# A graph transformer block on one core: mixed tokens stay in SBUF, their input sum is added while segments settle, and combining runs over five groups

## What was changed

The tile X with the mixed tokens is allocated for the whole kernel. `mix` ends after its last layer: the load of x + xn, the sum and the store to DRAM are gone. In `settle`, x + xn comes in ten half pieces through two buffers and VectorE adds it, and then beta, to X piece by piece, ahead of the wait for the piece's gathered rows; TensorE sums the columns of each finished piece, and `settle` ends with the mean. In `combine_and_route` the bias and the mean are one shift, and centring, squares and their sum run over five groups of ten tiles; after the gain, each group is scaled, added to X and measured, ScalarE normalises tile by tile (VectorE did), and TensorE transposes and multiplies by the gate two tiles behind, with four buffers for the transposed tiles and no loops. `collect` adds onto X. The loads of the bias, gamma and beta vectors move to `settle`. Left out below are declarations of tiles and semaphores.

```diff
@@ -678,14 +674,6 @@
                 wait_apart(sp, wm_ready, seen(l + 1), passed_sp)
                 load_first(l + 1)
             layer(L - 1)
-            sp.wait_ge(kbias_ready, seen(L))
-            for b in range(2):
-                sp.wait_ge(kexp_ready[b], seen(L * uses[b]))
-                sp.wait_ge(down_in_psum[b], seen(L * uses[b]))
-            in_halves(sp, extra, dram["x_plus_xn"].rearrange("(t p) d -> p t d", p=P), x_loaded)
-            sp.wait_ge(out_ready, seen(1))
-            in_halves(sp, dram["mix_out"].rearrange("(t p) d -> p t d", p=P), X, mix_stored)
-            sp.wait_ge(mix_stored, seen(32))
 
         @block.gpsimd
         def _(pool):
...
@@ -932,9 +920,7 @@
                 dve.wait_ge(wb_loaded, seen((l + 1) * (16 * 4)))
                 written_out(l, NG, [(3, residual(6, down_in_psum, down_taken, b2, res2_done))], *edges(l, "feed"))
 
-            dve.wait_ge(x_loaded, seen(32))
             dve.wait_ge(res2_done, seen(L * NG * 2))
-            dve.tensor_tensor(X[:], X[:], extra, ALU.add).then_inc(out_ready, 1)
 
         @block.tensor
         def _(pe):
...
@@ -1230,8 +1216,10 @@
     PT = NT // PIECES
     with ExitStack() as ctx:
         k = Kit(nc, ctx, "set")
-        acc, own = keep["acc"], keep["self"]
-        rows = k.sb("rows", [P, NT, RW])
+        rows, own, X, vecs = keep["acc"], keep["self"], keep["X"], keep["vecs"]
+        XT = PT // 2
+        xs = k.sb("xs", [P, 2, XT, D])
+        ones = k.sb("ones", [P, P])
         ends = k.sb("ends", [P, RW])
         heads_in = k.sb("heads_in", [P, RW])
         carry = k.sb("carry", [P, RW])
...
@@ -1275,11 +1265,18 @@
                 sp.dma_start(tile[:], io["dst"].rearrange("(a p c) -> a p c", a=1, p=P)[:, :, c].broadcast_to([HEADS, P]),
                              allow_slow_non_contiguous=True).then_inc(n["links_loaded"], 16)
             in_halves(sp, own, dram["node_rows"].rearrange("(t p) w -> p t w", p=P), n["own_loaded"])
+            for i, name in enumerate(("L0_gnn_bias", "L0_gnn_gamma", "L0_gnn_beta")):
+                sp.dma_start(vecs[:, i, :], row(io[name], P)).then_inc(n["vecs_loaded"], 16)
+            for u in range(2 * PIECES):
+                if u >= 2:
+                    sp.wait_ge(n["xs_added"], seen(u - 1))
+                in_halves(sp, xs[:, u % 2], dram["x_plus_xn"].rearrange("(t p) d -> p t d", p=P)[:, u * XT:(u + 1) * XT, :], xs_loaded[u % 2])
             sp.wait_ge(n["own_loaded"], seen(32))
 
         @block.gpsimd
         def _(pool):
             pool.indirect_dma_start(heads_in[:], None, out, bass.IndirectOffsetOnAxis(ap=keep["end_i"][:, 0:1], axis=0)).then_inc(heads_gathered, 16)
+            pool.memset(ones[:], 1.0).then_inc(n["ones_ready"], 1)
             pool.memset(spread[:], 1.0).then_inc(n["spread_ready"], 1)
             pool.wait_ge(n["spread_ready"], seen(1))
             pool.affine_select(out=spread[:], in_=spread[:], compare_op=ALU.is_ge, fill=0.0, base=0,
...
@@ -1355,6 +1352,14 @@
                 def wide(ap):
                     return ap[:, part, :, None].broadcast_to([P, PT, HEADS, DH])
 
+                for u in (2 * i, 2 * i + 1):
+                    dve.wait_ge(xs_loaded[u % 2], seen(32 * (u // 2 + 1)))
+                    half = X[:, u * XT:(u + 1) * XT, :]
+                    tt(half, half, xs[:, u % 2], ALU.add).then_inc(n["xs_added"], 1)
+                if i == 0:
+                    dve.wait_ge(n["vecs_loaded"], seen(48))
+                dve.wait_ge(n["xs_added"], seen(2 * i + 2))
+                step(tt(X[:, part, :], X[:, part, :], vecs[:, 2:3, :].broadcast_to([P, PT, D]), ALU.add))
                 dve.wait_ge(gathered[i], 16 * PT)
                 r_top = rows[:, part, D + HEADS:]
                 link(tt(r_top, r_top, keep["empty"][:, part, None].broadcast_to([P, PT, HEADS]), ALU.add))
...
@@ -1371,8 +1376,10 @@
                     dve.wait_ge(n["own_loaded"], seen(32))
                 step(tt(by_head(rows[:, part, 0:D]), by_head(rows[:, part, 0:D]), wide(w[:, 0]), ALU.mult))
                 link(tt(by_head(own[:, part, 0:D]), by_head(own[:, part, 0:D]), wide(w[:, 1]), ALU.mult))
-                tt(acc[:, part, 0:D], rows[:, part, 0:D], own[:, part, 0:D], ALU.add).then_inc(n["acc_ready"], 1)
-            dve.wait_ge(n["acc_ready"], seen(PIECES))
+                c.after()
+                tt(rows[:, part, 0:D], rows[:, part, 0:D], own[:, part, 0:D], ALU.add).then_inc(n["acc_ready"], 1)
+            dve.wait_ge(n["sum_in_psum"], seen(1))
+            link(ts(keep["mean"][:], ps_sum[:, 0:D], 1.0 / (P * NT), None, ALU.mult))
 
         @block.tensor
         def _(pe):
...
@@ -1393,6 +1400,12 @@
                 pe.transpose(ps_c[:, kc * 128:(kc + 1) * 128], sums[:, kc, 0:P], ident[:])
             pe.transpose(ps_c[:, D:D + HEADS], den_t[:, 0:P], ident[0:HEADS, 0:HEADS])
             pe.transpose(ps_c[:, D + HEADS:RW], run_top[:, 0:P], ident[0:HEADS, 0:HEADS]).then_inc(n["carry_in_psum"], 1)
+            pe.wait_ge(n["ones_ready"], seen(1))
+            for i in range(PIECES):
+                pe.wait_ge(n["acc_ready"], seen(i + 1))
+                for t in range(i * PT, (i + 1) * PT):
+                    last = pe.matmul(ps_sum[:, 0:D], ones[:], rows[:, t, 0:D], start=(t == 0), stop=(t == NT - 1))
+            last.then_inc(n["sum_in_psum"], 1)
 
         @block.scalar
         def _(act):
...
@@ -1490,38 +1500,32 @@
             tt, ts, stt = dve.tensor_tensor, dve.tensor_scalar, dve.scalar_tensor_tensor
 
             def by_row(ap):
-                return ap[:, None, :].broadcast_to([P, NT, D])
-
-            dve.wait_ge(n["consts"], seen(6))
-            dve.wait_ge(n["vecs_loaded"], seen(16 * 5))
-            tt(acc[:, :, 0:D], acc[:, :, 0:D], by_row(vecs[:, 0, :]), ALU.add).then_inc(n["out_ready"], 1)
-            dve.wait_ge(n["base_loaded"], seen(32))
-            link(tt(base[:], base[:], by_row(vecs[:, 2, :]), ALU.add))
-
-            dve.wait_ge(n["sum_in_psum"], seen(1))
-            link(ts(mean[:], ps_sum[:, 0:D], 1.0 / N, None, ALU.mult))
-            dve.wait_ge(n["out_ready"], seen(1))
-            tt(acc[:, :, 0:D], acc[:, :, 0:D], by_row(mean[:]), ALU.subtract).then_inc(n["centred"], 1)
+                return ap[:, None, :].broadcast_to([P, GT, D])
+
+            link(tt(mean[:], keep["mean"][:], vecs[:, 0, :], ALU.add))
+            link(tt(shift[:], vecs[:, 0, :], mean[:], ALU.subtract))
+            for g in range(GROUPS):
+                part = slice(g * GT, (g + 1) * GT)
+                tt(acc[:, part, 0:D], acc[:, part, 0:D], by_row(shift[:]), ALU.add).then_inc(n["centred"], 1)
             dve.wait_ge(n["sq_in_psum"], seen(1))
             link(ts(gain[:], ps_sq[:, 0:D], 1.0 / N, None, ALU.mult))
             rsqrt_eps(dve, c, mean[:], gain[:], (vtmp[:, 0, :], vtmp[:, 1, :]))
             link(tt(gain[:], mean[:], vecs[:, 1, :], ALU.mult))
-            dve.wait_ge(n["centred"], seen(1))
-            link(tt(acc[:, :, 0:D], acc[:, :, 0:D], by_row(gain[:]), ALU.mult))
-            tt(acc[:, :, 0:D], acc[:, :, 0:D], base[:], ALU.add).then_inc(n["x1_ready"], 1)
-            dve.wait_ge(n["x1_ready"], seen(1))
-
-            with dve.Fori(0, NT, 1) as t:
-                dve.bn_stats(stats[:, ds(t, 1), :], acc[:, ds(t, 1), 0:D]).then_inc(n["stat_done"], 1)
-            dve.wait_ge(n["stat_done"], seen(NT))
-            aggregate_stats(dve, c, ln_mean[:, :, 0], ln_var[:], stats, D)
-            rsqrt_eps(dve, c, rstd[:, :, 0], ln_var[:], (rtmp[:, 0, :], rtmp[:, 1, :]))
-            with dve.Fori(0, NT, 1) as t:
-                ts(rows[:, ds(t, 1), 0:D], acc[:, ds(t, 1), 0:D], ln_mean[:, ds(t, 1), 0], rstd[:, ds(t, 1), 0],
-                   ALU.subtract, ALU.mult).then_inc(n["h_ready"], 1)
-
-            for b in range(2):
-                dve.wait_ge(gate_done[b], seen(NT // 2))
+            dve.wait_ge(n["centred"], seen(GROUPS))
+            for g in range(GROUPS):
+                part = slice(g * GT, (g + 1) * GT)
+                link(tt(acc[:, part, 0:D], acc[:, part, 0:D], by_row(gain[:]), ALU.mult))
+                tt(X[:, part, :], X[:, part, :], acc[:, part, 0:D], ALU.add).then_inc(n["x1_ready"], 1)
+                dve.wait_ge(n["x1_ready"], seen(g + 1))
+                for t in range(g * GT, (g + 1) * GT):
+                    c.step(dve.bn_stats(stats[:, t, :], X[:, t, :]))
+                c.after()
+                aggregate_stats(dve, c, ln_mean[:, part, 0], ln_var[:, part], stats[:, part, :], D)
+                rsqrt_eps(dve, c, rstd[:, part, 0], ln_var[:, part], (rtmp[:, 0, part], rtmp[:, 1, part]))
+                stt(out=shifts[:, part], in0=ln_mean[:, part, 0], scalar=-1.0, in1=rstd[:, part, 0], op0=ALU.mult, op1=ALU.mult).then_inc(n["shifts_ready"], 1)
+
+            dve.wait_ge(n["gate_done"], seen(NT))
+            dve.wait_ge(n["vecs_loaded"], seen(32))
 
             def by_token(ap):
                 return ap[:, :, None].broadcast_to([P, NT, NX])
...
@@ -1564,25 +1568,32 @@
```

(121 more changed lines are left out.)

## What the kernel has to compute

```python
xn = _layernorm(x)                                   # x: 6250 tokens of 256
gnn = GAT(xn, edges)                                 # segment softmax over 200000 edges, 8 heads
#   out = segment_sum(msg, dst) + bias
#   mean, var = out.mean(0), out.var(0)              # over all 6250 tokens
#   gnn = (out - mean) * rsqrt(var + 1e-5) * gamma + beta + xn
mix = forward(xn)                                    # 4 layers: linear attention, GELU feed-forward
x = x + gnn + mix
h = _layernorm(x)
logits = h @ gate_w + gate_b                         # 8 experts, top 1, capacity 1.25 * T / E
y = expert(h) * prob * kept                          # relu(h w1 + b1) w2 + b2
return x + nan_to_num(y)
```

## The kernel as it stood

| | before |
|---|---|
| time, median of 3 (lowest, highest) | 4503.06 us (4496.82, 4503.07) |
| the profiled execution: its own time, span | 4509.79 us, 4508.0 us |
| PE (TensorE) busy | 3161.4 us, 70% |
| PEld (weight load) busy | 2741.6 us, 61% |
| DVE (VectorE) busy | 3101.0 us, 69% |
| ACT (ScalarE) busy | 1555.1 us, 34% |
| POOL (GpSimd) busy | 2433.0 us, 54% |
| mean granted clock of TensorE | 0.843 |

### Profiler output for the unedited kernel

The page is one execution under the profiler, slowest core; times in us unless marked ns, Lnnn a source line. Parts: engine busy times, 40 slices in busy tenths (PEclk is TensorE's granted clock), DMA queues, the critical chain, the costliest instruction groups (busy, mean ns, idle before and its releaser), DMA issues. The chain is left out here.

```text
span 4508.0 us, 53544 instructions
## 1 busy us (share of the span) xinstructions
PE 3161.4 (70%) x16064; PEld 2741.6 (61%) x16064; DVE 3101.0 (69%) x6454; ACT 1555.1 (34%) x3480; POOL 2433.0 (54%) x1881
## 2 busy tenths in 40 slices
PE   5592689965777997676799866769990044178890
PEld 4382578854656886565688755558880033178890
DVE  8434888877689877768887867798872446145557
ACT  3360144534323543541354354225440002022222
POOL 1457468886735887674488877538870700500006
PEclk8696889987899998789899988889995575589995
DMA  7444456667844666775466677636668340122214
GB/s 201 119 111 101 126 152 165 178 182 204 223 131 133 176 170 173 206 214 155 124 182 165 164 211 207 182 98 182 163 172 190 67 131 0 39 92 77 77 57 119
DMA packets 435399, 655.49 MB, mean 145 GB/s; under 512 B 217459, under 2 KB 362687, under 8 KB 421853
## 3 DMA queue, kind: packets, MB, share of 16 engines
q0 software_dynamic: 229152, 234.57, 21.1%
q10 hardware_dynamic: 67032, 251.55, 18.8%
q1 hardware_dynamic: 139065, 167.82, 13.5%
HBM read 354.06 MB, written 299.66 MB: 145 GB/s over the span
## 5 line engine op out<-in xcount | busy, mean ns | idle before, releaser
L721 POOL DMA_INDIRECT mix_got<-node_rows_dram,tok_ie x1600 | 2064.1, 1290 | 930.8 <-issue 478.6
L805 DVE SCALAR_TENSOR_TENSOR mix_got<-mix_got,mix_same_in 125x264 f32<-125x264 f32 x1500 | 749.4, 500 | 52.8
L1057 PE MATMUL mix_ps<-mix_w,mix_uT 128*125 128x256 f32 x3200 | 706.2, 379 | 0.0
L1067 PE MATMUL mix_ps<-mix_hT,mix_w 128*128 128x250 f32 x3200 | 703.6, 378 | 1.2 <-ACT mix_uT L1215 1.1
L1057 PEld LDWEIGHTS mix_ps<-mix_w,mix_uT 128*125 128x125 f32 x3200 | 600.4, 188 | 89.1
L1067 PEld LDWEIGHTS mix_ps<-mix_hT,mix_w 128*128 128x128 f32 x3200 | 607.1, 192 | 70.1 <-ACT mix_uT L1215 1.9
L789 DVE TENSOR_TENSOR mix_got<-mix_got 125x512 f32<-125x512 f32 x800 | 550.0, 688 | 120.7 <-ACT mix_got L1092 102.9
L1215 ACT ACTIVATE mix_uT<-mix_ps,mix_b 128x250 f32<-128x250 f32 x800 | 320.6, 473 | 207.3 <-PE mix_ps L1067 206.5
L1838 POOL DMA_INDIRECT coll_got<-ybuf_dram,held_slot x50 | 69.8, 1396 | 480.9 <-PEq L1815 466.0
L1134 ACT ACTIVATE mix_hT<-mix_ps,mix_ln 128x250 f32<-128x250 f32 x400 | 201.4, 557 | 270.8 <-PE mix_ps L952 192.0
L1122 ACT ACTIVATE mix_xhat<-tok_X,mix_shifts,mix_rstd 125x256 f32<-125x256 f32 x400 | 218.8, 602 | 218.4 <-DVE mix_shifts L833 125.8
(11 more groups left out here) (340 smaller groups left out, 5628.8 us busy)
## 6 DMA issues: line engine op xcount, KB each, us to landing
edge_out_dram<-mix_got ACTq DMA_DIRECT2D x100, 1904.0 KB
mix_hL<-hT_dram SPq DMA_DIRECT2D x200, 250.0 KB, 3.7
mix_got<-node_rows_dram,tok_ie POOLq DMA_INDIRECT x1600, 4.4
hT_dram<-mix_hT SPq DMA_DIRECT2D x100, 250.0 KB
edge_out_dram<-mix_got ACTq DMA_DIRECT2D x100, 221.0 KB
exp_w<-in_L_ffn_w_dram ACTq DMA_DIRECT2D x16, 1024.0 KB
mix_w<-in_L_mix_W_dram ACTq DMA_DIRECT2D x8, 1024.0 KB, 9.2
exp_tok<-buf_dram SPq DMA_DIRECT2D x32, 246.0 KB
```

The costliest lines, as they stand in the source:

```text
L721: pool.indirect_dma_start(got[:, b, c, 0:D + HEADS], None, dram["node_rows"], bass.IndirectOffsetOnAxis(ap=ie[:, e:e + 1], axis=0)).then_i ...
L805: edge.link(dve.scalar_tensor_tensor(out=got[:, b, c, 0:D + HEADS], in0=past, scalar=same_in[:, s % 2, c:c + 1], in1=got[:, b, c, 0:D + HE ...
L1057: last = pe.matmul(tok(ps[6 + g.b])[:, t, :], uT[:, g.b, f, t * P:(t + 1) * P], w2[:, f, :], start=(f == 0), stop=(f == FC - 1))
L1067: last = pe.matmul(feat(ps[2 + f // 2])[:, f % 2, :], w1[:, kc, f * 128:(f + 1) * 128], hT[:, g.b, kc, :], start=(kc == 0), stop=(kc == KC ...
```

## Measured

New time over old: 0.9639, so faster.

| | before | after |
|---|---|---|
| time, median (lowest, highest) | 4503.07 us (4496.82, 4503.51) | 4336.88 us (4336.41, 4345.84) |
| ratio to before, 95% interval | | 0.9639 (0.9622 to 0.9655) |
| the profiled execution: its time, span | 4509.79 us, 4508.0 us | 4336.41 us, 4334.7 us |
| VectorE busy, GpSimd busy | 3101.0 us, 2433.0 us | 3076.8 us, 2440.7 us |
| TensorE busy | 3161.4 us | 3152.7 us |

The kernel became 166 us faster, 3.6%. No engine became much less busy: VectorE lost 24 us of work and TensorE 9. What fell is the time in which engines waited for one another and for transfers.

What follows compares the result with a forecast made beforehand. It took the kernel between token mixer and experts as a serial chain, one engine or transfer at a time holding the clock; -56 + 22 - 77 - 35 = -146 gave 4356 us, range 4330 to 4390.

Steps and rivals of the forecast that it cites:

- The mixer's end: From the last edge store to settling: only that store, some 12 us, is left, so settling starts near 3406; minus 56.
- Settling: Settling stage, paced by GpSimd's gathers: added VectorE passes and a closing column sum and mean grow it from 141 to about 163.
- the last piece's column sum and the mean: End of settling: these now end the stage, plus 7 us.
- plus 15 for the added passes: Settling: 27 us of added VectorE passes delay gathers by roughly half a microsecond for each; plus 15.
- Combining up to the gain: Start of combining: one column sum and serial passes go, squares run as a flow; 115 us becomes about 38, minus 77.
- the column sum that moved away: Combining before the gain: one of two column sums, together 50.47 us of TensorE, goes away; part of the minus 77.
- From the gain to the last gate product: End of combining: 131 us, overlapped in five groups, becomes about 96; minus 35.
- The short chain of narrow steps: Behind the gain: four more short chains of 5 us on top of VectorE's 57, giving 77 to 80.
- The last group's gates: Behind the gain: the last group's gates follow VectorE's five groups with 15 us.
- a case in which the kernel would end slower: Settling, sums and mixer's end: stretched gathers plus 115, half-clock sums plus 32, edge store 27; about 4530 us; slower 0.02.

## Looking back

### Why the prediction was right

It said 4356 us, a range of 4330 to 4390, from four terms that add to -146; the time came out at 4337 us, 166 below before. The mechanism was right in three of the four. In settling the forecast had the wrong engine as the pace, and that its number came near is in part luck; behind the gain one size was off.

- **The mixer's end, forecast minus 56.** The forecast was that only the last edge store, some 12 us, would stand between the last edge step and settling. It was 11.46 us, where it had been 70.03, and settling started 60 us earlier (1.7 of them had arisen before that store). With the load, the pass and the store at the mixer's end put back, and x + xn no longer added in settling, the kernel took 4391.27 us; with neither, so that x + xn is missing from the result, it took 4333.3: 58 us for the three steps. In the trace with them put back the store takes 29.5 of these, up to the start of settling, and the load and the addition ahead of it the rest.
- **Settling, forecast plus 22.** It came to plus 15.6 in the profiled execution and to plus 20 to 22 in three of the experiments, which settle with the same code. Of the forecast's two parts, the last piece's column sum and the mean were put at 7 us and took 7. The other, plus 15 for the added passes, had its mechanism wrong: it took GpSimd's gathers as the pace and charged half a microsecond for each microsecond of VectorE. The fifty gathers took 86.9 us of GpSimd for 79.5 before the change, a quarter of a microsecond for each of some 28 us of added passes, and they were not the pace. VectorE first waited until x + xn had landed, the gathers ran ahead at 1.21 us each meanwhile, and VectorE then set the pace at 17.1 us a piece. With x + xn left out of settling the stage took 154 us, 3 us less than in the profiled execution of the changed kernel and 8 to 9 less than in the longer ones. So the size came out near the forecast because the wait and VectorE's own pace happened to add up to it. That settling took 157 to 163 us in executions of the same code fits that wait, since the second half piece was added 64 us after the stage's start in the shortest and 68 to 70 us in the longer ones; why the load varies stays open.
- **Combining up to the gain, forecast 38 us.** 38.0 measured. 58 of the 77 us are waits and passes that left: 12 of the 14 us of waiting for small loads (the last to land was the gate's bias), 19 for the stored tokens to come back, and two passes of 13.5. The forecast also counted on the column sum that moved away, but by the trace it had been hidden: it ran from 3629.9 to 3655.0 us, beside the wait for the stored tokens and the pass behind it, which ended at 3662.4. The other 19 us are the flow over groups: with one group the stretch took 56.8 us.
- **From the gain to the last gate product, forecast 96 us, measured 79.9.** This is the mis-sized term: 16 of the 27 us by which the four terms, -146, fell short of the -173 between the two traces (the others are 6 in settling and 4 at the mixer's end). VectorE was put at 77 to 80 us and took 66 for its five groups. The forecast carried over the 57 us of VectorE's passes from before the change, but those held 24.5 us for fifty tiles' statistics in a loop, 0.49 us each; written out, a tile takes 0.34. With the loop put back the stretch took 91.0 us, so the loop is 11 of the 16, 2 of them from one slow pass over it. The short chain of narrow steps was put at 5 us and takes 4.0. The last group's gates, put at 15 us, took 14 with the wait behind them, since a tile takes 1.15 us where it took 1.46; with TensorE's old order it takes 1.42 and the stretch 5 us more.

The forecast also named a case in which the kernel would end slower, at about 4530 us: every gather stretched to 3.51 us, plus 115; the column sums at half the clock, plus 32; the edge store holding up the mixer's end, plus 27. The 115 is too high: the fifty gathers already took 79.5 us before the change, so fifty of 3.51 us would add 96, and 15 of these are in the 4356 already. The same case comes to about 4496 us, not slower than 4503. None of the three happened.

The main cause of the gain is that the mixed tokens stay in SBUF, so that no load, addition and store stand in series at the mixer's end and no reload at the start of combining, and that they no longer pass through combining as one piece. In the traces it is 60 us at the mixer's end (58 by the two runs with and without its old end), 58 us of waits and passes at the start of combining, of which 19 are the wait for the reload, and 47 us for the flow over groups; 23 us more come from cheaper tiles, since with one group, too, the statistics took 16.4 us for 24.5 and the wait for the gates 60 for 74; and settling gives 16 back: 60 + 58 + 47 + 23 - 16 = 172, of 173 between the traces. The first and the third were put back and cost what the sum says: with one group in combining the kernel took 4384.0 us for 4336.88. The 58 us at the start of combining were read from its waits and passes and not put back; that part is argued from the trace, not shown by a run. The work did not shrink in step: VectorE is busy 24 us less in a kernel that is 166 us shorter. The fifty GpSimd scatters and the experts behind them took the same 657 us, only earlier.

### What to carry to other kernels

Where the profile shows engines taking turns, add up the stretches from hand-over to hand-over and not the busy times: a tile stored at the end of one stage and loaded at the start of the next costs the store (29.5 us here) and the wait for the load (19 us), besides the passes that stand between them and the wait for the stage's small loads. When a forecast takes a duration from a loop that the change writes out, take the loop's share off: here it was 0.15 us of 0.49 for each short VectorE instruction. And work added to an engine that waits for gathers is cheap as long as it fills that wait, even if it slows the gathers while it runs: 14 us of additions cost 3 to 9 us here.

### What the runs showed of the hardware

- A gather's GpSimd instruction takes 1.21 us alone and, in the rows of the run without x + xn in settling, 2.43 to 3.65 us while VectorE runs a `tensor_tensor` of 2.8 us with both inputs in SBUF. The Trainium skill, "SBUF — State Buffer", section "Who interferes with whom", states that such a VectorE instruction contends with a GpSimd instruction that reads SBUF, and these rows agree. The same section infers that a `tensor_tensor` does not hold up the generation of descriptors. These gathers, whose row numbers lie in SBUF, were held up, and the measurement decides for them; whether it was the reading of the row numbers or the writing of descriptors that waited, no run here tells.
- Short VectorE instructions in a loop start 0.49 us apart and 0.34 written out. The Trainium skill, "Advanced Engine Details and Errata", section "Control Flow Timing", gives about 108 ns for a compare and branch; 150 ns were lost for each iteration here, more than that one figure. Once, in the second of five passes over such a loop, they started about 0.69 us apart; what caused it was not tried.
- TensorE's granted clock was 0.50 from the gain to the last gate product, the lower of its levels (1.2 GHz), with TensorE busy 58.97 of 80 us, and equally before the change with 68.70 of 74. In the column sum ahead of it, 24.7 us without a gap behind an idle TensorE, it was 0.50 from 3566 to 3571 us and 0.98 from 3571 to 3590 us. The change made the gate's tiles shorter but did not raise the clock.
